# Splitting two weight blocks and making a pair's mixing weights at another place in the start of a fused AdaLN and FFN kernel

## What was changed

- The low part of B12 is kept during the first two pairs where T2 will be, and not where T1 will be.
- So T1 can be split in the second pair, right after T3 (high part on ScalarE, low part on VectorE), and T2 is split at the end of the second pair, where T1 was.
- The mixing weights of pair 3 (counted from 0) are made by VectorE at the start of the second pair, and not near its end; ScalarE places them ahead of the last gate of the pair, and not at its end.
- ScalarE negates T2 (for the sum T4) before it takes the high part of the gate `mid` of tile 2, and not after.

```diff
--- before.py
+++ after.py
@@ -569,7 +569,7 @@
 
                 a11, a12, a22 = ((op_hi[o], op_lo[o]) for o in (A11, A12, A22))
                 a21 = (a21_hi, a21_lo)
-                b12 = (w_hi[w_block(T4)], w_hi[w_block(T1)])
+                b12 = (w_hi[w_block(T4)], w_hi[w_block(T2)])
                 b22 = (w_hi[w_block(B22)], w_lo[w_block(B22)])
 
                 def wait_low(done, j):
@@ -872,22 +872,22 @@
                 negate(T3, 0, neg_t3_set)
                 for n in range(WP):
                     take_hi(T3, n)
+                for n in range(WP):
+                    take_hi(T1, n)
                 exponents(2)
                 exponents(3)
-                split_mid(2, plain_up, 4)
                 act.wait_ge(t2_made, 16)
                 negate(T2, 1, neg_t2_set)
+                split_mid(2, plain_up, 4)
                 split_high(A11, 2, y_ready, 10)
-                for n in range(WP):
-                    take_hi(T2, n)
                 split_high(S3, 2, s3_set, 1)
+                for m in range(2):
+                    place_mix(3, m)
                 split_mid(3, plain_up, 6, pc)
                 split_high(A12, 2, y_ready, 12)
                 act.wait_ge(a21_mm, 2)
                 for n in range(WP):
-                    take_hi(T1, n)
-                for m in range(2):
-                    place_mix(3, m)
+                    take_hi(T2, n)
 
             def body(p, k):
                 split_high(S2, p, s2_set, p - 1)
@@ -1156,7 +1156,7 @@
                 mix_for(1)
                 for n in range(WP):
                     dve.wait_ge(b12_hi_set, n + 1)
-                    nc.vector.tensor_tensor(w_hi[w_piece(T1, n)], w_raw[w_piece(T3, n)],
+                    nc.vector.tensor_tensor(w_hi[w_piece(T2, n)], w_raw[w_piece(T3, n)],
                                             w_hi[w_piece(T4, n)].bitcast(f32), ALU.subtract).then_inc(b12_lo_set, 1)
                 dve.wait_ge(c11_mm, 1)
                 route_logits(0, pa[:, SLOG])
@@ -1187,9 +1187,12 @@
                 split_low(A22, 1)
 
             def second_pair():
+                mix_for(3)
                 dve.wait_ge(neg_t3_set, WP)
                 for n in range(WP):
                     take_lo(T3, n)
+                for n in range(WP):
+                    take_lo(T1, n)
                 dve.wait_ge(c11_mm, 2)
                 route_logits(2, pa[:, SLOG])
                 route_choice(2)
@@ -1208,13 +1211,10 @@
                 split_low(S3, 2)
                 split_mid(3, pc)
                 split_low(A12, 2)
-                mix_for(3)
                 dve.wait_ge(neg_t2_set, WP)
                 for n in range(WP):
                     take_lo(T2, n)
                 plain_add(1, 1)
-                for n in range(WP):
-                    take_lo(T1, n)
 
             def body(p, k):
                 mixing = not last(p)
```

## The program it belongs to

```python
# per sample b
agg_w = einsum('bk,koi->boi', softmax(mlp(cond)), weight)
y     = einsum('boi,bih->boh', agg_w, x) + agg_b[:, :, None]
# per row of y
base   = einsum('bsd,od->bso', y, base_W)                # 1024 x 1024
probs  = softmax(einsum('bsd,ed->bse', y, router_W))     # 8 experts
w      = top2(probs), normalised, 0 for the others
mid    = einsum('bsd,edr->bser', y, lora_A) * w          # rank 16
out    = x + base + 2 * einsum('bser,erd->bsd', mid, lora_B)
```

## The kernel as it stood

| | before |
|---|---|
| median of 3 runs | 967.26 us (966.91 to 967.41) |
| the profiled execution's own time | 968.04 us |
| its span | 966.3 us |
| TensorE (PE) busy | 954.1 us, 99% |
| VectorE (DVE) busy | 739.2 us, 76% |
| ScalarE (ACT) busy | 236.8 us, 25% |
| GpSimd (POOL) busy | 294.5 us, 30% |
| mean granted TensorE clock | 0.998 of full speed |
| the chain that ended last | PE 95%, DVE 3%, issue 1% |

### Profiler output for the unedited kernel

The page is one execution under the profiler, slowest core; times in us unless marked ns, Lnnn a source line. Parts: engine busy times, 40 slices in busy tenths (PEclk is TensorE's granted clock), DMA queues, the critical chain, the costliest instruction groups (busy, mean ns, idle before and its releaser), DMA issues.

```text
span 966.3 us, 17804 instructions
## 1 busy us (share of the span) xinstructions
PE 954.1 (99%) x5765; PEld 880.7 (91%) x5765; DVE 739.2 (76%) x1641; ACT 236.8 (25%) x541; POOL 294.5 (30%) x228
## 2 busy tenths in 40 slices
PE   8999899999999999999999999999999999999997
PEld 6998799999999999999999999999999999999996
DVE  5858878777778777778777778777788777787774
ACT  5435122222122222222222222222222222222210
POOL 3002331233331333321333321333322333322331
PEclk9999999999999999999999999999999999999999
DMA  8766143332343332343333343323342323432311
GB/s 341 190 199 179 51 136 115 111 117 89 114 136 111 112 106 100 114 136 110 113 101 105 114 135 107 115 95 106 119 135 98 122 89 104 131 128 96 131 47 44
DMA packets 46693, 116.04 MB, mean 120 GB/s; under 512 B 20432, under 2 KB 20560, under 8 KB 45520
## 3 DMA queue, kind: packets, MB, share of 16 engines
q1 hardware_dynamic: 45824, 111.54, 34.6%
q0 software_dynamic: 576, 4.19, 2.2%
q10 hardware_dynamic: 272, 0.03, 0.0%
HBM read 77.97 MB, written 33.59 MB: 115 GB/s over the span
## 4 chain that ended last, share of the span: by engine, by line
PE 95%; DVE 3%; issue 1%; ACT 0%; POOL 0%; DVEq 0%; POOLq 0%; ACTq 0%
PE pc L499 17%; PE pb L510 13%; PE pa L510 12%; PE y_ps L471 11%; PE pb L513 9%; PE pa L513 9%; PE pd L499 8%; PE pc L554 4%; PE pd L554 4%; PE pc L536 1%; PE pa L524 1%; PE pd L536 1%; PE pb L524 1%; PE pd L544 1%; DVE w_lo L928 1%
## 5 line engine op out<-in xcount | busy, mean ns | idle before, releaser
L471 PE MATMUL y_ps<-mix_w,x_sb 128*128 128x128 f32 x1024 | 194.9, 276 | 0.1
L394 POOL TENSOR_TENSOR out_sb<-out_sb,u 128x512 f32<-128x512 f32 x90 | 127.8, 1449 | 202.2 <-DVE u L1109 202.2
L471 PEld LDWEIGHTS y_ps<-mix_w,x_sb 128*128 128x128 f32 x1024 | 168.6, 191 | 12.8 <-DVE ya L1014 0.5
L364 POOL TENSOR_TENSOR ya<-ya 128x512 f32<-128x512 f32 x30 | 40.4, 1345 | 384.6 <-DVE ya L1014 384.6
L1014 DVE TENSOR_TENSOR ya<-y_ps,bias_sb 128x512 f32<-128x512 f32 x128 | 87.7, 685 | 39.2 <-PE y_ps L471 35.7
L499 PE MATMUL pc<-w_hi,s_hi 128*128 128x512 f32 x240 | 99.1, 413 | 0.0
L510 PE MATMUL pa<-w_hi,a_hi 128*128 128x376 f32 x240 | 94.6, 394 | 0.7 <-ACT p L825 0.7
L499 PE MATMUL pc<-w_hi,s_lo 128*128 128x512 f32 x240 | 94.4, 393 | 0.0
L499 PE MATMUL pc<-w_lo,s_hi 128*128 128x512 f32 x240 | 93.8, 391 | 0.0
L810 ACT ACTIVATE exps<-logits,neg_max 128x8 f32<-128x8 f32 x64 | 19.3, 301 | 271.3 <-DVE neg_max L1031 271.3
L817 ACT ACTIVATE mid_hi<-pd 128x128 fp32r<-128x128 f32 x62 | 17.2, 278 | 276.1 <-PE pd L544 276.1
(11 more groups left out here) (214 smaller groups left out, 2554.7 us busy)
## 6 DMA issues: line engine op xcount, KB each, us to landing
x_sb<-in_x SPq DMA_DIRECT2D x64, 512.0 KB, 3.9
out_sb<-in_x SPq DMA_DIRECT2D x64, 512.0 KB, 4.3
out<-out_sb SPq DMA_DIRECT2D x64, 512.0 KB, 2.7
w_raw<-in_base_t SPq DMA_DIRECT2D x5, 1024.0 KB, 12.3
w_raw<-neg POOLq DMA_DIRECT2D x4, 1024.0 KB, 11.4
bias_sb<-bias_rows SPq DMA_DIRECT2D x62, 64.0 KB, 4.9
w_raw<-in_side SPq DMA_DIRECT2D x1, 544.0 KB, 8.7
lb_raw<-in_lora_b SPq DMA_DIRECT2D x1, 512.0 KB, 15.0
```

What stands on the lines that cost most here:

```text
L364: nc.gpsimd.tensor_tensor(y_block(0, 1), y_block(0, 1), y_block(0, 0), ALU.subtract).then_inc(s3_set, 1)
L394: nc.gpsimd.tensor_tensor(o, o, u2[:, :], ALU.add).then_inc(done, 1)
L471: mm = nc.tensor.matmul(y_ps[q % 2][:, j * P:(j + 1) * P], x_sb[m][:, c * P:(c + 1) * P], mix_w[m][:, :], start=True, stop=True)
```

## On the chip

Change in run time: -0.45%.

| | before | after |
|---|---|---|
| median of 5 runs | 967.26 us (966.78 to 968.06) | 962.72 us (962.65 to 963.99) |
| ratio | | 0.9955 (95% interval 0.9945 to 0.9966) |
| profiled execution, its own time | 968.04 us | 962.68 us |
| its span | 966.3 us | 960.9 us |
| TensorE busy | 954.1 us | 951.2 us |

The account below looks back on a forecast made before the run. TensorE was taken to bound the kernel, busy 954 of 966 us; removing 2.4 us of wait and 1.7 us of slow clock, 4.1 us together, gave 963.2 us, 8 in 10 between 962.4 and 965.0.

Parts of the forecast that it names:

- The wait, forecast at 2.4 us: Third pair: the mixing gate's transpose on TensorE waits 2.4 us for VectorE's u2; this wait should vanish.
- The clock, forecast at 1.7 us: Behind the u2 wait the granted clock averages 0.57 over 4 us; 1.7 us of lost matmul work should return.
- the term that the prediction put at nothing: Third pair: u2's wait was called the one sizeable gap near the change; no gain from another wait was counted.
- about 3 us reach u2: VectorE's queue, third pair: of 4.1 + 2.3 us removed, 3 us reaches u2, which would start near 104.5.
- T2's low part: VectorE's split of T2 at its new place was said to have slack and add nothing.
- The 0.7 us by which u2 was to end ahead of TensorE's need: Third pair: u2 would end at 105.2, while TensorE wants it at 105.9.
- T1's low part to end at about 63.3: Second pair: T1's low part ends near 63.3 on VectorE, just ahead of the logits at 63.98, pushing nothing.
- The forecast danger to the other side: Second pair: late T1 split or T2 negation idles TensorE and costs clock, near 970 us; slower had chance 0.02.

## Review

### Why the prediction was right, and what it left out

**The main cause.** The kernel is bound by TensorE. In the third pair TensorE transposes the gate `mid` into `pd`, and it can start only when VectorE has read `pd` to form u2, the sum of `pd` and an earlier product (`make_u2`). The change makes VectorE reach u2 3.3 us sooner, and so takes away the transpose's wait of 2.4 us and the slow clock that followed it. The proof is a run of the changed kernel in which only four multiplications (2.9 us) were put on VectorE right ahead of u2: TensorE waited 2.33 us again, the granted clock fell to 0.57 over 4 us as in the kernel before, and the kernel took 966.89 us, against 962.72 us for the change and 967.26 us before.

**The sum.** Forecast were 2.4 us of wait and 1.7 us of slow clock, 4.1 us together and 963.2 us; measured were 4.5 us and 962.72 us.

- The wait, forecast at 2.4 us: the transpose stood 2.77 us behind the matmul before it, and now 0.23 us, which is 2.5 us. The row's idle time of 2.4 us is a little less than that, because it counts from the modelled end of the last matmul.
- The clock, forecast at 1.7 us: from the transpose to the next product with `lb_hi` TensorE took 5.96 us (108.28 to 114.24), at 1.2 GHz for a part of it, and now takes 4.35 us (104.53 to 108.88) at 2.4 GHz: 1.6 us. With four multiplications put ahead of u2 it took 5.97 us again (107.28 to 113.25), with two of them 4.41 us (106.36 to 110.77). The Trainium skill ("TensorE: Matmul & The Clock Gate", section "Wait — 56ns, not 53.3ns?") states that back-to-back matmuls start their number of columns divided by 1.2 GHz apart while the clock is at its lower level. The slow stretch agrees: a matmul of 376 columns and one of 272 took 0.54 us together from start to start (109.53 to 110.07), which is 648 / 1.2 GHz.

```profile
109.53 0.52 PE L510 MATMUL pb<-w_lo,a_hi 128*128 128x376 f32 x1
109.85 0.43 PE L513 MATMUL pb<-w_lo,a_hi 128*128 128x272 f32 x1
110.07 0.52 PE L510 MATMUL pb<-w_hi,a_lo 128*128 128x376 f32 x1
```

- Left out: 0.4 us. This is the term that the prediction put at nothing. It took u2's wait for the only loss. VectorE was also late with the bias addition of the mixing results, and the weights of a mixing matmul waited 0.54 us for it (PEld, 100.57), which pushed TensorE by 0.4 us: from the landmark (the first matmul of the product A12 in the third pair) to the matmul ahead of the transpose it took 14.88 us before and 14.49 us after. This wait does not stand in TensorE's own rows, only in those of its weight loads. With u2 alone held up by four multiplications this wait stayed away (14.50 us), and from the landmark to the end the kernel took 0.4 us less than the kernel before.

**How much VectorE gets ahead: the right number for a reason that is mostly another.** The prediction said that of the 4.1 us (mixing weights) and 2.3 us (T1's low part) which leave VectorE's queue about 3 us reach u2, because VectorE meets results that ScalarE and TensorE have yet to make, the T4 high part and the second product. Counted from the landmark u2 starts 3.3 us sooner (16.91 to 13.59 us behind it). But of the 3.1 us that do not reach u2, the wait for ScalarE's T4 high part is 0.17 us, a wait for ScalarE's `a_hi` another 0.35 us, and no wait for a product of TensorE stands there. The largest part, 2.0 us, is T2's low part, of which the prediction said that it adds nothing: it now stands where the mixing weights stood, beside GpSimd's work, and takes 4.35 us in place of 2.35 us. (The last 0.6 us is in smaller shifts.) That 3 us came out near 3.3 us was luck. Moved alone, the mixing weights bring u2 only 1.9 us forward, not 4.1 us, since T2's low part then takes 4.55 us, and T1's low part alone 2.2 us, nearly all of its 2.3 us. The 0.7 us by which u2 was to end ahead of TensorE's need became 0.45 us (104.08, and the transpose at 104.53), also because TensorE itself arrives 0.4 us sooner.

**Both moves are needed, the sooner negation is not.** With the mixing weights alone moved the kernel took 964.08 us and the transpose still waited 0.86 us; with the places of T1 and T2 alone changed it took 963.82 us and waited 0.51 us. In both the clock stayed at 1.00, which is why each alone already brings over two thirds of the gain. With the negation of T2 put back into its old place the kernel took 962.85 us, the same as with it.

**No harm where the work went.** The prediction put mixing and T1 into VectorE's idle time of the second pair and expected T1's low part to end at about 63.3, some 0.7 us before the logits at 63.98. It ended 0.86 us before them (62.33 and 63.19), and counted from the landmark neither the logits nor the gate moved by more than 0.03 us. The forecast danger to the other side, a late gate there, did not come about.

### What to carry to other kernels

Before pricing a wait of TensorE, look at what the granted clock does behind it, and take the cost from start to start, not from the idle column: here 2.4 us of idle time cost 2.5 us and 1.6 us more in slow clock, and 0.51 us of idle time cost 0.68 us and no slow clock. When work is taken out of a queue, see which other engine runs at that time: the instruction that moves up may inherit the slow place. And read the waits of the weight loads beside those of the matmuls, since a small wait can stand only there.

### What the runs showed of the hardware

The granted clock did not fall in proportion to the wait. Idle times of TensorE of 0.51, 0.86 and 0.88 us in front of the transpose left the granted clock at 1.00 in the stretch of 4 us read behind them (107 to 111); with 2.33 and 2.37 us it fell to 0.57 over 4 us, that is, to the 1.2 GHz level for over 3 us. The runs have no wait between these.

VectorE's subtraction of two tiles in SBUF took longer beside these instructions of GpSimd. In the changed kernel, GpSimd's timeline at that time:

```profile
81.80 1.62 POOL L382 TENSOR_TENSOR s<-s,ya 128x512 f32<-128x512 f32 x1
83.38 2.27 POOL L385 TENSOR_TENSOR ya<-ya,s 128x512 f32<-128x512 f32 x1
```

The two halves of T2's low part (82.39 to 86.7) ran largely beside this and took 4.35 us; before, they ran after GpSimd's work and took 2.35 us. With the mixing weights alone moved they stood in the same place and took 4.55 us. No run took GpSimd's work away, so the cause is read from the timelines. An instruction of VectorE with one input was not slowed: in the kernel before, the reduction of the mixing weights ran beside the same GpSimd work (84.18 to 85.92), in

```profile
84.80 0.69 DVE L944 TENSOR_REDUCE summed<-scaled 128x64 f32<-128x512 f32 x1
```

and it took 0.69 us there as elsewhere. The Trainium skill ("GPSIMD Engine Reference", section "1. Specifications") states that GpSimd shares its SBUF interfaces with VectorE, with contention for VectorE instructions that have two SBUF inputs. These traces agree, with 2.0 us for one weight block. But not every such overlap costs VectorE time: the same subtraction took 0.68 us in the kernel before and 1.58 us in the changed kernel (in this order below), both times while GpSimd added to `out_sb` (L394).

```profile
109.53 0.68 DVE L1023 TENSOR_TENSOR a_lo<-ya,a_hi 128x512 fp32r<-128x512 f32 x1
105.67 1.58 DVE L1023 TENSOR_TENSOR a_lo<-ya,a_hi 128x512 fp32r<-128x512 f32 x1 [0.20 <-ACT a_hi L806]
```
